# A block with adaLN: the first modulation moved into the projection weights, and eleven weight pages cast to bf16 in DRAM ahead of use

### Which function is being tuned?

```python
mod = (_silu(c) @ wmod).reshape(8, 6, 1, -1)          # c [8, 1024], wmod [1024, 6*1024]
sa, ca, ga, sb, cb, gb = (mod[:, 0], ..., mod[:, 5])
ga = (2 * (ga >= 0) - 1) * jnp.maximum(jnp.abs(ga), 0.25)   # the same for gb
h = _layernorm(x) * (1 + ca) + sa                     # x [8, 2048, 1024]
x = x + ga * attn(h)
h = _layernorm(x) * (1 + cb) + sb
x = x + gb * ffn(h)

# attn: 8 query heads of 128, 2 key/value heads, latent width 32, causal
q = x @ wq; k_lat = x @ wk_down; v_lat = x @ wv_down
k = k_lat @ wk_up; v = v_lat @ wv_up                  # [.., 32] @ [32, 128]
y = softmax(causal(q k^T * 128**-0.5)) v; return y @ wo

# ffn: a shared expert and 8 routed ones, the top 2 of each token, width 512
shared = silu(x @ W_shared_gate) * (x @ W_shared_up) @ W_shared_down
routed = sum over the top 2 of prob * ((silu(x @ W_gate[e]) * (x @ W_up[e])) @ W_down[e])
return shared + routed
```

### Which lines change?

Columns of `wmod` come in another order: the scale `ca` first, then the shift `sa`. The scale multiplies the folded query weights (in their eviction) and the key and value weights; unscaled copies are kept, from which TensorE computes the shift's share as a bias per projection, added when a projection is evicted. The rows are transposed without scale and shift. The schedule of the start is written out anew: sums of the second block stand between other steps, the projections before the bias, their evictions ("ev") after it. Two of the first four rows are normalised by GpSimd instead of ScalarE. Eleven weight pages (five late ones, six of expert 7) are cast from fp32 to bf16 into a DRAM tensor ("pc", four at the start, seven in the third attention block), and SyncE's queue loads them from there ("late", "w7"); expert 7's halves now wait for one routed tile each.

```diff
-MCOL = (0, 1, 2, 4, 3, 5)
+MCOL = (1, 0, 2, 4, 3, 5)
...
+LATE = (4, 5, 22, 8, 23)
...
+def start_of_core():
+
+    def t(dc):
+        return [("wqt", dc)]
+
+    def f(dc):
+        return [("wqf", dc)]
+
+    def sums(m, a, b):
+        return [("ma", m, k) for k in range(a, b)]
+
+    def pj(r):
+        return [("pj", 0, r, k) for k in range(4)]
+
+    s = sums(0, 0, 8) + [("wup", 0)] + t(0) + t(1) + [("st", 0), ("mc", 0), ("kv", 0)]
+    s += f(0) + t(2) + f(1) + [("st", 1)] + t(3) + f(2) + [("st", 2)] + t(4) + f(3) + t(5) + f(4)
+    s += [("st", 3), ("rs", 0)] + [("n1", i) for i in range(4)] + sums(1, 0, 1) + t(6) + f(5) + sums(1, 1, 2)
+    s += t(7) + f(6) + sums(1, 2, 3) + prep_turn(0) + f(7) + pj(4) + pj(0) + pj(1) + sums(1, 3, 8)
+    s += [("st", 4), ("st", 5), ("mc", 1)] + pj(2) + [("st", 6), ("st", 7), ("rs", 1)]
+    s += [("n1", i) for i in range(4, 8)] + [("lwo", h) for h in range(8)] + [("pc", n) for n in range(4)]
+    s += [("bs", 0)] + pj(3) + [("bs", 1)] + pj(5)
+    s += [("ev", 0, 4), ("k2", 0), ("ev", 0, 0), ("ev", 0, 1), ("kn", 0), ("ev", 0, 2), ("ev", 0, 3), ("q2", 0)]
+    s += [("ev", 0, 5), ("qn", 0)] + sums(2, 0, 2) + prep_turn(1) + sums(2, 2, 6) + prep_project(1)[:5]
+    return s
...
-    s += [("ma", 0, 0), ("wup", 0)] + [("ma", 0, k) for k in range(1, 8)] + [("mc", 0)]
-    for dc in range(NDC + 1):
-        if dc < NDC:
-            s.append(("wqt", dc))
-        if dc:
-            s.append(("wqf", dc - 1))
-    s += prep_rows(0) + [("ma", 1, k) for k in range(8)] + [("mc", 1)]
+    s += start_of_core()
     sums = [[("ma", m, k) for k in range(8)] for m in range(6)]
     rows = [[("mr", m, 0), ("mr", m, 1)] for m in range(6)]
     fold = [("wo", g, d) for g in range(2) for d in range(2)]
-    s += prep_turn(0) + weave(prep_project(0), prep_rows(1))
-    s += prep_turn(1) + prep_project(1)[:5]
-
-
-    f = weave(weave(prep_project(1)[5:], sums[2]), prep_rows(2))
-    f = with_weights(f, [("lwo", h) for h in range(8)] + loads((15, 16, 17), UPP))
-    s += merge_early(attention(0), f, 11, with_weights(rows[2] + fold, loads((16, 17), LOW)))
-
-    f = weave(weave(prep_turn(2) + prep_project(2), sums[3] + rows[3]), prep_rows(3))
+    f = weave(prep_project(1)[5:], sums[2][6:] + prep_rows(2))
+    f = with_weights(f, loads((15, 16, 17), UPP))
+    s += merge_early(attention(0), f, 11, with_weights(rows[2] + fold + sums[3][:4], loads((16, 17), LOW)))
+
+    f = weave(weave(prep_turn(2) + prep_project(2), sums[3][4:] + rows[3]), prep_rows(3))
     f = with_weights(f, loads((18, 19), LOW) + loads((8, 9), LOW))
     s += merge_early(attention(1), f, 21, with_weights(sums[4] + rows[4], loads((10, 11), LOW)))
 
     f = weave(prep_turn(3) + prep_project(3), sums[5] + rows[5])
     f = with_weights(f, loads((12, 13, 14, 15), LOW) + loads((20, 21), LOW))
+    f += [("pc", n) for n in range(4, 11)]
...
-            10: loads((21,), UPP), 13: [("s_f", 0)] + loads((4, 5, 22), UPP)}
+            10: loads((21,), UPP), 13: [("s_f", 0), ("late", 0), ("late", 1), ("late", 2)]}
...
-    s += [("gat", NT), ("gat", NT + 1)] + loads((8, 23), UPP) + [("xt", NT), ("gat", NT + 2)]
+    s += [("gat", NT), ("gat", NT + 1), ("late", 3), ("late", 4), ("xt", NT), ("gat", NT + 2)]
...
+    d_w16 = nc.dram_tensor("w_bf16", [11, 128, 4 * HE], BF16, kind="Internal")
+        wq_raw = [high("wq_raw%d" % k, [128, 4, 4, 128], BF16, 7 + k) for k in range(2)]
+        wv_in = high("wv_in", [128, NDC, 64], BF16, 16, 1024)
+        wkv_raw = high("wkv_raw", [128, NDC, 128], BF16, 15, 2048)
+        sa_wide = high("sa_wide", [128, NDC, 128], BF16, 12)
...
         def n1_done(i):
-            return (a_n1, i + 1) if i < 4 else (g_n1, i - 3)
+            return (a_n1, i + 1) if i < 2 else (g_n1, i - 1)
...
+                def load_late(n):
+
+                    if n == 0:
+                        sync.wait_ge(d_pre, 11 * 16)
+                        sync.wait_ge(p_map, 4)
+                    elif n == 3:
+                        sync.wait_ge(v_tab, 1)
+                    k = LATE[n]
+                    sync.dma_start(out=w_region(UPP + PLACE.get(k, k)), in_=d_w16[n]).then_inc(d_late, 16)
+
+                def load_last(n):
+
+                    sync.wait_ge(p_dn, 2 * (NT + n))
+                    cols = slice(2 * HE * (n % 2), 2 * HE * (n % 2 + 1))
+                    sync.dma_start(out=w_region(n // 2)[:, cols], in_=d_w16[5 + n // 2][:, cols]).then_inc(d_w7, 16)
...
-                def weights_last(n):
-                    gpsimd.wait_ge(p_dn, 2 * NT)
-                    fetch(n // 2, 7, n // 2, slice(2 * (n % 2), 2 * (n % 2) + 2))
+                def pieces(e, q):
 
                     if q < 4:
+                        src = (dwsg, dwsu)[q // 2] if e == E else (dwgate, dwup)[q // 2][e]
+                        return src.rearrange("(h p k) n -> h p k n", h=2, k=4)[q % 2]
+                    return dwdown[e].rearrange("(c p) n -> p c n", p=128)[:, 2 * (q % 2):2 * (q % 2) + 2, :]
+
+                def fetch(region, e, q):
+
+                    view = "p (k n) -> p k n"
+                    dst = w_region(region).rearrange(view, k=4 if q < 4 else 2)
+                    gpsimd.dma_start(out=dst, in_=pieces(e, q)).then_inc(d_ws if e == E else d_wm[q // 2], 16)
+
+                def convert(n):
+
+                    if n == 4:
+                        gpsimd.wait_ge(v_macc, 44)
+                    e, q = held(UPP + PLACE.get(LATE[n], LATE[n])) if n < 5 else (7, n - 5)
+                    dst = d_w16[n].rearrange("p (k n) -> p k n", k=4 if q < 4 else 2)
+                    gpsimd.dma_start(out=dst, in_=pieces(e, q)).then_inc(d_pre, 16)
...
                         if c == 0:
                             pe.wait_ge(a_wq, 8)
-                            pe.wait_ge(d_kv, 32)
-                            pe.wait_ge(v_kvb, 1)
+                            pe.wait_ge(v_kvs, 1)
...
+                def shift_bias(half):
+
+                    b = XB[("bs", half)]
+                    claim(b)
+                    if half == 0:
+                        pe.wait_ge(v_mod, 2)
+                        pe.wait_ge(v_raw, 8)
+                        pe.wait_ge(v_kvb, 1)
+                        for r in range(5):
+                            for dc in range(NDC):
+                                w = wkv_raw[:, dc, :] if r == 4 else wq_raw[dc // 4][:, dc % 4, r, :]
+                                t = pe.matmul(ps[b][:, r:r + 1], w, sa_bf[:, dc:dc + 1], start=(dc == 0), stop=(dc == NDC - 1))
+                    else:
+                        pe.wait_ge(a_sa, 1)
+                        pe.wait_ge(d_kv, 32)
+                        for dc in range(NDC):
+                            t = pe.matmul(ps[b][:, 64:128], sa_wide[:, dc, :], wv_in[:, dc, :], start=(dc == 0),
+                                          stop=(dc == NDC - 1))
+                    freed[b] = (v_bias, half + 1)
+                    t.then_inc(p_bias, 1)
...
-                        pe.wait_ge(d_wm[2], 7 * 2 * 16)
+                        pe.wait_ge(d_wm[2], (7 * 2 - 5) * 16)
+                        pe.wait_ge(d_late, 5 * 16)
...
+                def raw_fold(dc):
+                    vec.wait_ge(p_wqm, dc + 1)
+                    vec.tensor_copy(wq_raw[dc // 4][:, dc % 4, :, :].rearrange("p a (g n) -> p a g n", g=2)[:, :, :, 0:32],
+                                    ps[XB[("wqf", dc)]][:, 0:256].rearrange("p (g a n) -> p a g n", g=2, a=4)
+                                    ).then_inc(v_raw, 1)
+
+                def scale_kv():
+                    vec.wait_ge(v_mod, 1)
+                    vec.wait_ge(d_kv, 32)
+                    vec.wait_ge(v_kvb, 1)
+                    vec.tensor_tensor(wkv_bf[:], wkv_raw[:], ca_col[:, :, None].to_broadcast([128, NDC, 128]), ALU.mult)
+                    vec.tensor_tensor(wv_bf[:], wv_in[:], ca_col[:, :, None].to_broadcast([128, NDC, 64]),
+                                      ALU.mult).then_inc(v_kvs, 1)
+
+                def shift_bias(half):
+                    vec.wait_ge(p_bias, half + 1)
+                    bank = ps[XB[("bs", half)]]
+                    if half == 0:
+                        vec.wait_ge(d_const, 80)
+                        vec.tensor_copy(qk_bias[:, 0:4], bank[:, 0:4])
+                        vec.tensor_scalar_add(qk_bias[:, 4:5], bank[:, 4:5], lane_c[:, 4:5]).then_inc(v_bias, 1)
                     else:
+                        vec.tensor_copy(v_bias_row[:], bank[:, 64:128]).then_inc(v_bias, 1)
...
-                    vec.tensor_scalar(hT_at(dc, 512 * c, 512), psb[XB[("tr", c, q)]][:, 512:1024], ca_col[:, dc:dc + 1],
-                                      sa_col[:, dc:dc + 1], ALU.mult, ALU.add).then_inc(v_hT, 1)
+                    vec.tensor_copy(hT_at(dc, 512 * c, 512), psb[XB[("tr", c, q)]][:, 512:1024]).then_inc(v_hT, 1)
...
-                        t = vec.tensor_copy(q_slot(c, r), bank)
+                        if c == 0:
+                            vec.wait_ge(v_bias, 1)
```

(111 more changed lines are left out.)

### What did one profiled run look like?

How to read it: one execution, slowest core, us unless ns; L and a number is a source line. 1 busy time by engine, 2 the same in 40 slices (tenths; PEclk the granted TensorE clock), 3 DMA queues, 4 the chain that set the end, 5 groups by cost and what they waited for, 6 DMA issues and landing times.

```text
span 749.6 us, 14540 instructions; the slowest of 8 cores (737.2 to 749.6 us)
## 1 busy us (share of the span) xinstructions
PE 581.1 (78%) x4067; PEld 275.8 (37%) x4067; DVE 383.6 (51%) x589; ACT 319.2 (43%) x428; POOL 268.9 (36%) x254
## 2 busy tenths in 40 slices
PE   0427675876887777776859999599888999999991
PEld 0425332321322222222335555255444455555440
DVE  4555388775446867775755665233323333333341
ACT  0162352765776567766314443133322333333330
POOL 3000525070000203214100043236666676766654
PEclk9967696996898789978979999799999999999997
DMA  8999659999930868879998796969999988887886
GB/s 211 241 305 340 114 141 207 242 250 206 227 132 13 186 180 229 252 216 263 198 195 223 207 255 165 224 163 142 155 134 154 151 133 130 134 132 122 131 123 85
DMA packets 51784, 137.04 MB, mean 183 GB/s; under 512 B 7008, under 2 KB 7488, under 8 KB 51712
## 3 DMA queue, kind: packets, MB, share of 16 engines
q0 software_dynamic: 27360, 62.42, 54.4%
q1 hardware_dynamic: 23040, 73.41, 29.9%
q10 hardware_dynamic: 1312, 0.28, 0.2%
HBM read 128.47 MB, written 39.32 MB: 224 GB/s over the span
## 4 chain that ended last, share of the span: by engine, by line
PE 30%; DMA 30%; issue 15%; DVE 11%; ACT 7%; POOL 3%; SPq 1%; ACTq 1%; DVEq 0%; POOLq 0%
DMA y<-yb,idx_s 21%; PE sp L1099 5%; ACT pT L1693 4%; PE sp L993 4%; PE ps L1017 3%; DMA wm<-wmod 3%; PE ps L1099 3%; PE sp L1103 3%; DVE acc L1250 2%; POOL y L817 2%; PE ps L948 2%; DMA identb<-c_identb 2%; DMA xg<-h_rows,idx_g 2%; DMA h_rows<-h2o 1%; SPq L593 1%
## 5 line engine op out<-in xcount | busy, mean ns | idle before, releaser
L1693 ACT ACTIVATE pT<-sp 128x1024 bf16<-128x1024 f32 (+3 forms) x160 | 133.8, 894 | 75.6 <-PE sp L1000 45.0
L1103 PE MATMUL sp<-w_q,xT 128*128 x624 | 149.6, 383 | 6.1 <-issue 4.4
L817 POOL DMA_INDIRECT y<-yb,idx_s x78 | 123.0, 1577 | 71.8 <-DMA y<-yb,idx_s 47.3
L1528 DVE TENSOR_TENSOR act_s<-sp,silu_s 128x512 bf16<-128x512 f32 x55 | 38.0, 692 | 159.4 <-PE sp L1103 136.7
L1726 ACT COPY xT<-ps 128x1024 bf16<-128x1024 bf16 x55 | 55.6, 1010 | 95.0 <-PE ps L1092 94.9
L1740 ACT ACTIVATE silu_s<-sp 128x512 bf16<-128x512 f32 x55 | 32.8, 597 | 142.3 <-PE sp L1103 104.9
L1103 PEld LDWEIGHTS sp<-w_q,xT 128*128 128x128 bf16 x624 | 59.6, 98 | 75.4 <-issue 23.1
L993 PE MATMUL sp<-q_aug,k_aug 64*128 64x512 bf16 (+3 forms) x320 | 57.7, 398 | 27.0 <-ACT pT L1693 26.1
L707 POOL TENSOR_TENSOR st_mv<-st_mv,lane_c 128x1 f32<-128x1 f32 x16 | 8.9, 556 | 188.9 <-DVE st_mv L1380 188.9
L1547 DVE SCALAR_TENSOR_TENSOR yb<-ps,w_slot,gbv 128x512 f32<-128x512 f32 x78 | 58.6, 751 | 34.7 <-PE ps L1103 27.9
L1103 PE MATMUL ps<-w_q,actT 128*128 x312 | 73.7, 379 | 1.1 <-ACT actT L1732 1.1
(11 more groups left out here) (208 smaller groups left out, 798.8 us busy)
## 6 DMA issues: line engine op xcount, KB each, us to landing
wm<-wmod SPq DMA_DIRECT2D x48, 512.0 KB, 16.1
xr<-x SPq DMA_DIRECT2D x16, 512.0 KB, 19.4
xw<-x SPq DMA_DIRECT2D x16, 512.0 KB, 9.0
y<-xw SPq DMA_DIRECT2D x16, 512.0 KB, 7.3
w_q<-w_up POOLq DMA_DIRECT2D x14, 512.0 KB, 14.5
w_q<-w_down POOLq DMA_DIRECT2D x14, 512.0 KB, 15.9
w_q<-w_gate POOLq DMA_DIRECT2D x14, 512.0 KB, 12.5
yb<-y SPq DMA_DIRECT2D x12, 512.0 KB, 6.8
```

What stands on the lines that cost most here:

```text
L817: gpsimd.indirect_dma_start(dy_half[:, :], bass.IndirectOffsetOnAxis(ap=idx_s[:, dch, r:r + 1], axis=0), yb[:, r % 3, cols], None, compute ...
L1103: m = pe.matmul(dst, lhsT, w_q[k // 4][:, bass.ds(o, HE)], start=start, stop=stop)
L1528: vec.tensor_tensor(act_s[:], ps[1][:, :], silu_s[:], ALU.mult).then_inc(v_act, 1)
L1693: act.activation(pT[:, u % 4, :, 0:w], sp[u % 2][:, :, 0:w], ACT.Exp).then_inc(a_exp, 1)
```

### What were the times without the change?

| what | value |
|---|---|
| time, median of 3 runs | 749.41 us (748.78 to 749.98) |
| the profiled execution: time / span of its slowest core | 751.17 us / 749.6 us |
| TensorE busy | 581.1 us (78%) |
| VectorE, ScalarE, GpSimd busy | 383.6, 319.2, 268.9 us |
| mean granted TensorE clock, core 1 | 0.899 |
| GpSimd's DMA queue | 62.42 MB, 54.4% of 16 engines' span |
| SyncE's and ScalarE's DMA queue | 73.41 MB, 29.9% |

### Did it help?

The kernel now needs 1.3% less time.

The changed kernel takes 739.14 us (737.25 to 740.26), against 749.69 us for the kernel before; the ratio is 0.9865 with a 95% interval of 0.9835 to 0.9895. It is faster, by 10.5 us where 24 were forecast, and outside the range of 714 to 738. Times here are medians that leave out the executions, of whichever kernel, in which the cores of one die showed a lower clock and the time was some per cent longer.

A forecast was written before the change was run, and what follows sets the result against it. Late data bounds the start and the shared-to-routed change, shared DMA engines the routed tiles; 10.5 (start) + 1 (first block) + 6 (gather) + 7 (routed tiles) - 0.5 (casts) = 24 us, from 749.4 to 725.4 us, range 714 to 738.

The forecast's parts named there:

- the sum's silent assumption: Whole kernel: 10.5 + 1 + 6 + 7 - 0.5 = 24 us, with no term for early gain lost in later attention blocks.
- 0.5 us for the casts: Mostly third attention block: charge for transfers added by the casts in DRAM, as that block computes rather than waits for weights.
- The strongest case against the forecast: Casts hold up GpSimd's queue and x and weight loads, held banks and bias steps eat early gain: about 753 us; slower 0.06.
- attention beginning 10.5 us earlier: Start: transposes and most projections run ahead of the last sums, so attention begins near 84, 10.5 us earlier.
- the first block 1 us shorter: First attention block: second-modulation sums moved into VectorE's waits may give 1 us more.
- not 4: Start: estimate of 4 us for evictions and squares, after some 3 us of bias matmuls and copies.
- not at 70: Start: q norms come at about 70 instead of 80.18, with 14.5 us from there to the scores as before.
- 6 us: Between shared and routed tiles: 6 us less from a faster first gather, with weight pages as bf16 on SyncE's queue.
- the 5.5 that was put in: Between shared and routed tiles: first gather takes 5.5 us instead of 11.44.
- the two windows of the forecast: Routed tiles, while expert 7's weights load: windows of 55 and 40 us in which TensorE idles 4.95 and 4.63 us.
- the forecast of 7: Routed tiles: half the bytes read and no issue on GpSimd give back 7 of 9.6 us idle; scatters keep the rest.

### Why was the prediction wrong?

**Main cause.** The forecast was 24 us, the kernel got 10.5. The early gain was made in full and lost again in attention: the changed kernel was 11.1 us ahead at the end of the first attention block (124.7 against 135.8 us) and 0.8 us behind at the end of the fourth (346.3 against 345.5). Most of the loss is the order of work, which the change also rewrote in the second and third block: with four sums of a modulation put back alone, the second block got 3.2 us back, and with the casts taking no places between score tiles, the third got 6.4. It was lost mostly as slower work and not as waiting: over blocks 2 to 4 TensorE's busy time for the same work grew from 156.5 to 164.7 us and its idle time from 52.8 to 57.6 (medians of the cores). The step that failed is the sum's silent assumption that an earlier start carries through attention unchanged, with 0.5 us for the casts; blocks 2 to 4 cost 2.9 + 4.4 + 3.5 = 10.8 us.

**Block 2: four sums in the way.** Four sums of the fourth modulation, moved to the end of the first block, kept VectorE on core 0 from 125.24 to 130.18 us while TensorE waited 3.35 us for copies behind them. With these sums alone put back, and the block so in its earlier order, block 2 fell from 58.8 to 55.6 us, and its time at 1.2 GHz from 27.3 to 17.1 us. The Trainium skill ("PSUM — Partial Sum Buffer", Engine vs sequencer instructions) states that VectorE's queue is strictly first in, first out; the trace agrees, as the copies begin at 130.10, when the last sum is ending, though the transposes they read were done by 126.50.

**Block 3: the places of the casts, not their transfers.** Seven casts counted as seven pieces when work is spread between score tiles, so TensorE's own pieces stood elsewhere, and it waited 3.2 us for the gate's rows and 1.7 us for an eviction. Without these places, with every cast still running, the block fell from 77.9 to 71.5 us. With ten of eleven casts left out and the places kept it stayed at 77.9, though the DMA engines' busy share on core 0 fell from 1.02 to 0.50. The strongest case against the forecast had named casts that hold up loads; in this block that was not it.

**What a displaced piece costs: the clock more than the wait.** On core 0, block 3's TensorE work took 57.71 us with the casts' places and 53.22 without them, at granted clocks of 0.86 and 0.94: 4.5 of the 5.6 us are the same work with more of it at 1.2 GHz instead of 2.4. In block 2 it was 2.5 of 3.1 us, from the four sums. TensorE's idle time changed by only 1.1 and 0.6 us, as other waits grew when these went. The forecast counted waits and left out the clock. Which of the moved waits lowers the clock is not shown.

**Block 4: late rows of x, and a part that stays open.** It took 84.0 us instead of 80.5, with the same pieces in the same order in every kernel here, so the order within it is not the cause. With ten of the eleven casts left out it was 80.5 again. One part is loads that the casts hold up, as the strongest case against the forecast had said. In the kernel with all casts and without their places, where the block took 89.3 us, the last cast landed 1.3 to 3.0 us after the block had begun, VectorE waited 2.4 to 4.4 us for rows of x on all eight cores, and TensorE behind it 6.8 to 9.0 us. In the changed kernel VectorE waited for such rows on four cores, up to 2.5 us, and on none when the kernel was measured again. With one cast or none it waited for them on no core, and TensorE 2.6 to 2.9 us. The other part is the clock. The block's length goes roughly with its time at 1.2 GHz: 5.4 us at 80.5, 10.2 at 81.9, 17.5 at 84.0, 25.9 at 85.6. The last of these is with one cast, the sums put back and no places, and with the new start and no cast at all single cores took from 79.7 us (4.6 at 1.2 GHz) to 86.0 (28.0): a slow block 4 needs no casts. What lowers the clock in this block, and how much of that the casts bring about, stays open.

**The start: right in sum, wrong in its parts.** The forecast had attention beginning 10.5 us earlier and the first block 1 us shorter. It began 2 us earlier and the block was 9.2 us shorter (40.0 to 30.8), together 11.2 against 11.5. The start missed because the second modulation's last sum ended at 61.18 and not at 58.3 us, a projection already queued on TensorE stood between that sum and the bias (3.19 us from 66.18 on), and the evictions and squares behind the bias took 7.2 us (70.84 to 78.06) and not 4: the q norms came at 78.06, not at 70. In the block VectorE's busy time fell from 32.9 to 23.0 us and TensorE's idle time from 12.6 to 6.4; six of the eight sums of the third modulation were now done before it. That these sums are what shortened it is argued, as no run moves them alone. The two misses nearly cancel, and as far as the runs show that is luck.

**The change from shared to routed tiles: right in kind, smaller.** Forecast were 6 us. The first gather took 7.27 us instead of 11.44, not the 5.5 that was put in, and the way from the last shared tile to the first routed one fell by 3.6 us (15.4 to 11.8). With the new start alone it took 15.7, and 11.4 to 12.6 in three kernels on the same chip that load the late pages as bf16, so this gain is the late pages'. The gather still shares the DMA engines with three page loads that SyncE issued from 468.15 us on, just ahead of it. The Trainium skill ("DMA: Bandwidth & Descriptors", Issuing engines are not separate DMA queues) says that transfers of all issuing engines run on the same 16 DMA engines and interleave; the 7.27 us, against a median of 4.6 us over all gathers of the changed kernel, agree.

**The routed tiles: right.** TensorE's idle time in the two windows of the forecast (505 to 600 us), where the kernel before loads expert 7, fell from 9.6 us to 2.2 (slowest cores), 7.4 us against the forecast of 7. Over all cores, the first twelve routed tiles fell from 77.7 to 72.9 us and the other 27 from 159.6 to 157.1. Most of this is the weights': with the new start alone the 39 tiles took 234.8 us, and 227.8 to 230.1 in three kernels on the same chip that load expert 7 as bf16.

**The balance.** Over the median core: start and first block -11.1 us, blocks 2 to 4 +10.8, the way into the shared tiles +0.9, the shared tiles -0.3, the way to the routed tiles -3.6, the routed tiles -7.3: together -10.6 us. Medians of stages don't add up exactly; the median core's whole span fell by 10.3 (741.8 to 731.5).

### What carries over to other kernels?

An earlier start is worth what is left of it at the end of the last stage that follows: read the gain at each boundary, on all cores, before it is booked. When pieces are spread evenly over a loop, only those that cost the bound engine time should count, because one that costs it nothing still moves all the others. On an in-order helper engine, keep work that has time away from the spot just ahead of a copy that frees a PSUM bank. And read the granted clock beside the waits: here TensorE's idle time changed by 0.6 and 1.1 us in two blocks, while the same matmuls took 2.5 and 4.5 us more at the lower clock.

### What did the runs show that was not expected?

- Placement alone moved a block of identical work by 6.4 us (77.9 to 71.5). The 71.5 lies below the kernel before the change (73.5), though the block's pieces stand in the same order there: it ran 14.4 us at 1.2 GHz against 8.2. So the block's own order does not fix its clock, and why the two differ is not shown.
- Casts that filled the DMA engines for a whole attention block (busy share 1.02 instead of 0.50) did not lengthen that block, although the seven pages cast from down weights took a median of 46.3 us to land in the changed kernel.
- The start without any cast reached 735.89 us, a ratio of 0.984, and the whole change had ratios of 0.9865 and 0.9785 in its two measurements: the intervals overlap, so no run here shows that the casts add to the start's gain as a whole, although the stages that they aim at did become shorter (the routed tiles by 4.7 to 7.0 us against the start alone, on the same chip).
